# Queries by token tile, scores and exponentials by PSUM bank, new orders in every queue, and feed-forward weights stored unit by unit

**Profile.** One profiled execution on the slowest core, in us unless ns is written; L12 is line 12 of the kernel. 1 busy time (PEld: TensorE's weight loads), 2 busy tenths in 40 slices (PEclk: granted clock), 3 DMA queues, 4 the chain that ended last, 5 costly groups with the idle time before them and its releaser, 6 DMA issues.

```text
span 209.1 us, 2610 instructions; the slowest of 8 cores (203.6 to 209.1 us)
## 1 busy us (share of the span) xinstructions
PE 181.7 (87%) x777; PEld 104.2 (50%) x777; DVE 146.1 (70%) x222; ACT 122.2 (58%) x284; POOL 141.9 (68%) x98
## 2 busy tenths in 40 slices
PE   6329999994595998929899999999999999999991
PEld 6329574432374867619443544355444544444440
DVE  0433589948878889778888999868977988452022
ACT  2022532759999598969485578665955775641000
POOL 1333007968878997849999486999997699845000
PEclk9955799888666799995598889999888998889998
DMA  5999998100007980896455882226659255555214
GB/s 118 290 330 365 331 341 194 52 0 3 0 6 134 290 176 2 187 200 116 94 110 151 200 235 67 53 52 129 121 40 208 56 100 94 110 100 100 50 39 163
DMA packets 54581, 28.27 MB, mean 135 GB/s; under 512 B 50779, under 2 KB 50907, under 8 KB 54056
## 3 DMA queue, kind: packets, MB, share of 16 engines
q1 hardware_dynamic: 54280, 28.11, 56.8%
q10 hardware_dynamic: 288, 0.00, 0.1%
HBM read 14.48 MB, written 1.05 MB: 74 GB/s over the span
## 4 chain that ended last, share of the span: by engine, by line
PE 63%; DMA 11%; ACT 9%; POOL 6%; issue 5%; DVE 3%; SPq 1%; ACTq 0%; DVEq 0%; POOLq 0%
PE tp L892 23%; PE sc L906 11%; PE tp L812 7%; DMA dnT<-in_wkT 6%; PE tp L879 4%; PE tp L906 4%; POOL half L472 4%; PE sc L802 3%; ACT probs L1062 3%; DMA gu<-half 3%; POOL w_raw L280 3%; PE tp L774 3%; DMA xT<-half 2%; PE tp L864 2%; PE sc L848 2%
## 5 line engine op out<-in xcount | busy, mean ns | idle before, releaser
L892 PE MATMUL tp<-gu,xT 128*128 128x512 f16 (+1 forms) x288 | 63.0, 384 | 0.3 <-DMA xT<-half 0.3
L472 POOL TENSOR_TENSOR half<-w_raw,half 128x1024 f16<-128x1024 f32 (+1 forms) x23 | 47.1, 2051 | 13.2 <-ACT half L468 13.2
L257 POOL TENSOR_TENSOR w_raw<-w_raw,w_rec 128x1024 f32<-128x1024 f32 (+1 forms) x17 | 31.8, 1883 | 24.5 <-DVE w_rec L252 24.4
L892 PEld LDWEIGHTS tp<-gu,xT 128*128 128x128 f16 x288 | 29.3, 102 | 33.5 <-issue 17.0
L268 DVE SCALAR_TENSOR_TENSOR w_raw<-sq,w_raw 128x1024 f32<-128x1024 f32 (+1 forms) x23 | 26.8, 1167 | 6.7 <-ACT sq L263 6.6
L468 ACT ACTIVATE half<-w_raw 128x1024 f16<-128x1024 f32 (+1 forms) x23 | 23.6, 1024 | 10.1 <-POOL w_raw L280 5.5
L263 ACT ACTIVATE sq<-w_raw 128x1024 f32<-128x1024 f32 (+1 forms) x23 | 23.1, 1002 | 7.3 <-DVE w_raw L274 4.8
L906 PE MATMUL sc<-dnT,gu 128*128 128x512 f16 x99 | 24.3, 403 | 0.0
L280 POOL TENSOR_TENSOR w_raw<-w_raw,w_amax 128x1024 f32<-128x1024 f32 (+1 forms) x12 | 22.3, 1860 | 0.4 <-DVE w_raw L274 0.3
L227 DVE TENSOR_REDUCE w_amax<-w_raw 128x64 f32<-128x1024 f32 (+1 forms) x17 | 19.5, 1170 | 3.9 <-DMA w_raw<-in_ffn_w 3.9
L274 DVE SCALAR_TENSOR_TENSOR w_raw<-sq,w_raw 128x1024 f32<-128x1024 f32 (+1 forms) x16 | 18.3, 1143 | 0.3
(11 more groups left out here) (110 smaller groups left out, 267.6 us busy)
## 6 DMA issues: line engine op xcount, KB each, us to landing
w_raw<-in_ffn_w SPq DMA_DIRECT2D x16, 512.0 KB, 15.7
x_res<-in_x SPq DMA_DIRECT2D x2, 512.0 KB, 6.9
dnT<-in_wkT SPq DMA_DIRECT2D x1, 1024.0 KB, 11.9
dnT<-in_wvT SPq DMA_DIRECT2D x1, 1024.0 KB, 14.6
gu<-in_wqT SPq DMA_DIRECT2D x1, 1024.0 KB, 16.1
wo<-in_woT SPq DMA_DIRECT2D x1, 1024.0 KB, 7.6
out<-x_res SPq DMA_DIRECT2D x4, 256.0 KB, 2.3
gu<-half SPq DMA_TRANSPOSE x17, 4.5
```

What stands on the lines that cost most here:

```text
L257: nc.gpsimd.tensor_tensor(blocks(u.values[n]), blocks(u.values[n]), per_block(u.rec[n]), ALU.mult) \
L472: engine.tensor_tensor(halves_of(kind, n, 1), whole_of(kind, n), halves_of(kind, n, 0), ALU.subtract) \
L892: last = nc.tensor.matmul(bank_of(name)[:, 0:width], yT[:, a, c, t * P:(t + 1) * P], gu[:, units_[0]:units_[-1] + 1, :, w, c * P:(c + 1) * P],
```

**Timings so far.**

| | us |
|---|---|
| median of 3 runs | 211.37 |
| lowest, highest | 209.05, 212.10 |
| the profiled execution | 210.94 |
| its span (slowest core; the others from 203.6) | 209.1 |
| TensorE busy (share of the span) | 181.7 (87%) |
| VectorE busy | 146.1 (70%) |
| GpSimd busy | 141.9 (68%) |
| ScalarE busy | 122.2 (58%) |

**Reference program.**

```python
def attention(q, k, v, ...):
    qh = _split_heads(q @ w_q.T + b_q)
    kh = _split_heads(k @ w_k.T + b_k)
    vh = _split_heads(v @ w_v.T + b_v)
    scores = jnp.einsum('bhsd,bhtd->bhst', qh, kh) / jnp.sqrt(jnp.float32(d_k))
    attn = jax.nn.softmax(scores, axis=-1)
    out = jnp.einsum('bhst,bhtd->bhsd', attn, vh)
    ...
    return concat @ w_o.T + b_o

def fp4_quant_dequant(x):
    xb = x.reshape(shape[:-1] + (shape[-1] // 16, 16))
    scale = jnp.maximum(jnp.max(jnp.abs(xb), axis=-1, keepdims=True) / 6.0, 1e-12)
    idx = jnp.searchsorted(_MID, jnp.abs(xb / scale))
    return (_GRID[idx] * jnp.sign(xb) * scale).reshape(shape)

x = x + attention(_layernorm(x), ctx, ctx, ...)
y = _layernorm(x)
h = jax.nn.silu(fp4(y) @ fp4(w_gate).T) * (fp4(y) @ fp4(w_up).T)
x = x + fp4(h) @ fp4(w_down).T
```

**Change tried.**

- `queries` takes a token tile (all 4 groups of channels, 128 columns each) in place of a group (all tokens, 512 columns). The copy with bias moves from ScalarE to VectorE and takes one tile.
- `scores`, `scores_max` and `exps` take a tile and one of its three banks; the turn of the exponentials waits only for the banks that it reads, as does the next tile's `scores`.
- The queue's loads begin with a feed-forward unit, and units lie between the attention weights. The orders of nearly all calls on all engines are new.
- The feed-forward weights lie in HBM so that the 128 rows of a unit follow each other; before, a unit's rows were 33 pieces of 2 KB apart.

```diff
-            def queries(g):
+            def queries(e):
                 pe.wait_ge(ld_wq, 16)
-                for e in range(TILES):
-                    wait_copied(pe, ("x", e))
-                next_bank(("q", g))
-                for c in range(KC):
-                    last = nc.tensor.matmul(bank_of(("q", g))[:, :], wq[:, c, g * P:(g + 1) * P], xT[:, c, :],
-                                            start=(c == 0), stop=(c == KC - 1))
+                wait_copied(pe, ("x", e))
+                next_bank(("q", e))
+                for g in range(GROUPS):
+                    for c in range(KC):
+                        last = nc.tensor.matmul(bank_of(("q", e))[:, g * P:(g + 1) * P], wq[:, c, g * P:(g + 1) * P],
+                                                xT[:, c, e * P:(e + 1) * P], start=(c == 0), stop=(c == KC - 1))
                 last.then_inc(turned, 1)
...
-            def scores(e):
+            def scores(e, bank):
                 if e == 0:
-                    for g in range(GROUPS):
-                        wait_copied(pe, ("q", g))
-                    pe.wait_ge(spread_copied, len(CHUNKS))
+                    pe.wait_ge(k_copied, KEY_STEPS)
+                    if bank < 2:
+                        pe.wait_ge(spread_copied, (3, len(CHUNKS))[bank])
                 else:
-                    pe.wait_ge(exp_done, e)
...
+                    pe.wait_ge(exp_done, nth("exps", e - 1, bank))
+                wait_copied(pe, ("q", e))
...
-            def exps(e):
+            def exps(e, bank):
...
-                act.wait_ge(smax_done, 2 * e + 2)
-                for h in range(HEADS):
+                act.wait_ge(smax_done, nth("scores_max", e, bank))
+                for h in bank_heads(bank):
...
+            def copy_queries(e):
+                dve.wait_ge(bq_ready, 1)
+                wait_turned(dve, ("q", e))
+                nc.vector.scalar_tensor_tensor(qT[:, :, e * P:(e + 1) * P],
+                                               bank_of(("q", e))[:, :].rearrange("p (g t) -> p g t", g=GROUPS),
+                                               float(DH) ** -0.5, bq_scaled[:, :].unsqueeze(2).to_broadcast([P, GROUPS, P]),
+                                               ALU.mult, ALU.add).then_inc(free[FILL["q", e][0]], 1)
...
-                sp.dma_start(w_units.values[u], ffn_w[:, pieces[0]:pieces[-1] + 1, :]
-                             .rearrange("p a b -> p (a b)")).then_inc(ld_w[u], 16)
+                sp.dma_start(w_units.values[u], ffn_w[pieces[0] * P * D:(pieces[-1] + 1) * P * D]
+                             .rearrange("(p n) -> p n", p=P)).then_inc(ld_w[u], 16)
...
+            load_u(0)
+            load_x(1)
+            load_u(1)
             load_ctx()
-            load_x(1)
             load_x(0)
             load_wk()
-            load_u(0)
+            load_u(2)
+            load_u(3)
+            load_bo()
+            load_wq()
+            load_bv()
+            load_u(4)
+            load_u(9)
             load_wv()
-            load_bv()
...
```

TensorE's queue in attention, its first part after the change:

```diff
             warm()
+            turn_x(2)
+            turn_x(3)
             product_k()
-            turn_x(3)
+            turn_largest(0)
             turn_x(0)
+            turn_x(1)
+            spread_largest(0)
+            queries(0)
+            queries(3)
+            scores(0, 2)
             product_v()
-            turn_x(1)
-            turn_x(2)
+            queries(1)
+            turn_probs(0, 1, 1)
             spread_v()
-            queries(0)
-            queries(1)
+            scores(1, 2)
             queries(2)
-            queries(3)
-            turn_largest(0)
-            spread_largest(0)
-            scores(0)
+            scores(0, 1)
             turn_largest(1)
+            scores(0, 0)
             spread_largest(1)
...
```

More of the change, by code:

```diff
@@ L53, with bank_heads @@
 CHUNK_HEADS = [range(at // CTX, (at + w - 1) // CTX + 1) for at, w in CHUNKS]
-SCORE_PARTS = []
-for g in range(GROUPS):
-    own = range(g * HG, (g + 1) * HG)
-    SCORE_PARTS.append([(b, min(part), len(part)) for b in range(SBANKS)
-                        if (part := [h for h in own if h // PER_BANK == b])])
+def bank_heads(bank):
+    return range(bank * PER_BANK, min((bank + 1) * PER_BANK, HEADS))
+SCORE_PARTS = [[(g, min(part), len(part)) for g in range(GROUPS)
+                if (part := [h for h in bank_heads(bank) if h // HG == g])] for bank in range(SBANKS)]
+FILL_BANKS = {(half, f): sorted({(half * HALF * CTX + col) // CTX // PER_BANK
+                                 for at, w in FILLS[f] for col in (at, at + w - 1)})
+              for half in range(2) for f in range(2)}
 ROUND_K = 2.0 ** 23 / 12.0
@@ L113 @@
          for i, (name, slot) in enumerate(SILU_ORDER)}
-LAST_QUERIES = max((("q", g) for g in range(GROUPS)), key=lambda name: FILL[name][2])
+LAST_QUERIES = max((("q", e) for e in range(TILES)), key=lambda name: FILL[name][2])
 SEQUENCE = {
[L119 to L125, removed]
+    "add_bias": (3, 1, 2, 0),
+    "add_residual": (2, 1, 3, 0),
+    "down": ((0, 1), (0, 0), (0, 2), (0, 3), (4, 1), (4, 3), (1, 3), (4, 0), (4, 2), (1, 1), (1, 2), (1, 0),
+        (2, 2), (2, 3), (2, 0), (2, 1), (3, 2), (3, 0), (3, 1), (3, 3), (5, 2), (5, 1), (5, 3), (5, 0)),
+    "exps": ((0, 2), (1, 2), (0, 1), (0, 0), (1, 1), (1, 0), (2, 0), (2, 2), (2, 1), (3, 0), (3, 2), (3, 1)),
+    "h_bound": (0, 4, 1, 2, 5, 3),
+    "h_factors": (0, 4, 1, 2, 5, 3),
@@ L126 @@
     "h_high": (0, 4, 1, 2, 3, 5),
-    "h_inverse": (0, 4, 1, 2, 3, 5),
+    "h_inverse": (0, 4, 1, 2, 5, 3),
     "h_low": (0, 4, 1, 2, 3, 5),
[L129 to L133, removed]
+    "h_maxima": (0, 4, 1, 2, 5, 3),
+    "h_over_scale": (0, 4, 1, 2, 5, 3),
+    "h_round": (0, 4, 1, 2, 5, 3),
+    "h_rounded": (0, 4, 1, 2, 5, 3),
+    "h_squares": (0, 4, 1, 2, 5, 3),
@@ L152 @@
     "x_statistics": (1, 0),
[L153 to L156, removed]
+    "y_bound": (0, 1, 2, 3),
+    "y_factors": (0, 1, 2, 3),
+    "y_high": (0, 1, 2, 3),
+    "y_inverse": (0, 1, 2, 3),
     "y_layernorm": (0, 1, 2, 3),
[L158 to L159 removed]
+    "y_low": (0, 1, 2, 3),
+    "y_maxima": (0, 1, 2, 3),
     "y_minus_mean": (0, 1, 2, 3),
[L161 removed]
+    "y_over_scale": (0, 1, 2, 3),
     "y_root": (0, 1, 2, 3),
[L163 to L165 removed]
+    "y_round": (0, 1, 2, 3),
+    "y_rounded": (0, 1, 2, 3),
+    "y_squares": (0, 1, 2, 3),
     "y_statistics": (0, 1, 2, 3),
[L167 removed]
+    "y_times_scale": (0, 1, 2, 3),
 }
@@ L483, in program, with probs_of @@
         down_bank = [*(sc[:, t, :] for t in range(SBANKS)), bank_of(("d", 3))[:, :]]
+        def probs_of(e, bank):
+            heads = bank_heads(bank)
+            return probs[:, e % 2, heads[0] * CTX:(heads[-1] + 1) * CTX]
         def group_amax(k):
@@ L673, in _ @@
             identity()
+            constants()
             x_root(1)
-            constants()
+            w_over_scale(0)
+            w_over_scale(1)
             x_root(0)
[L677 to L684, removed]
+            add_bias(3)
             w_over_scale(2)
             w_over_scale(3)
+            w_times_scale(1)
+            add_bias(1)
             w_times_scale(0)
-            w_over_scale(6)
-            w_over_scale(9)
+            w_over_scale(4)
             w_low(0)
[L691 to L697, removed]
+            add_bias(2)
             w_low(1)
             w_times_scale(3)
+            w_over_scale(8)
+            w_low(3)
+            add_bias(0)
+            w_over_scale(5)
+            w_over_scale(7)
+            w_low(2)
+            w_over_scale(9)
+            w_over_scale(10)
+            w_times_scale(4)
+            w_low(8)
+            w_times_scale(7)
+            w_low(4)
             w_low(7)
-            add_bias(2)
-            add_bias(3)
             y_root(0)
-            w_low(3)
+            w_over_scale(6)
+            w_times_scale(10)
             w_low(5)
+            y_over_scale(0)
             y_root(1)
-            y_over_scale(0)
-            w_times_scale(10)
             w_over_scale(13)
+            y_times_scale(0)
+            y_low(0)
             w_low(10)
             y_over_scale(1)
-            y_times_scale(0)
             w_times_scale(9)
-            y_low(0)
+            y_root(2)
+            w_low(9)
             y_times_scale(1)
-            w_low(9)
+            w_over_scale(16)
             y_low(1)
-            w_over_scale(16)
-            y_root(2)
             w_times_scale(6)
@@ L953, in _ @@
-            scores(3)
-            turn_probs(2, 0, 1)
-            turn_probs(2, 0, 0)
-            turn_att(1)
+            scores(3, 0)
+            turn_probs(2, 1, 1)
+            scores(3, 1)
+            turn_att(1)
+            turn_probs(2, 0, 0)
+            turn_probs(2, 0, 1)
+            scores(3, 2)
+            turn_probs(2, 1, 0)
+            out_product(1)
+            turn_probs(3, 0, 0)
+            weigh_values(2, 0)
             weigh_values(2, 1)
-            weigh_values(2, 0)
@@ L972, in _ @@
```

(319 more changed lines are left out.)

394 lines of the change are left out of this document (147 added, 247 removed), and 46 rows, old and new, of tables (FILL_ORDER, HALF_ORDER, SILU_ORDER, SQUARE_ORDER).

**Effect.** Change in run time: -7.1%.

| | before | after |
|---|---|---|
| median, us | 211.35 (4 runs) | 195.18 (4 runs) |
| lowest, highest | 209.05, 212.10 | 194.52, 196.33 |
| ratio | | 0.929, 95% interval 0.918 to 0.941 |
| the profiled execution; its span | 210.94; 209.1 | 196.33; 194.3 |

What follows compares the result with a forecast made beforehand. TensorE was taken to bound the kernel through the gate, up and down products. Costs of 8 us against gains of 8 us idle time and 2 us clock gave net -2 us: 209.5 us, range 204.0 to 214.5.

Steps and rivals of the forecast that it cites:

- sum of costs of 8 us: Ahead of the gate products: about 6.5 us more TensorE work for the narrower query product, plus later key weights.
- gains of 10: Ahead of the gate products: 8 of TensorE's 11.9 idle us would go, and 2 us come from a better clock.
- the early start of the line: Weight preparation on GpSimd, ahead of the gate products: would start some 10 us earlier; no separate saving given.
- TensorE's idle time: Idle 7.49 us from 50 to 70 us and 4.40 from 90 to 110; 8 of the 11.9 us expected to go.
- queries: Query product cut from 32 records, 15.4 us, to 128 narrow ones, 20 to 24 us; about 6.5 us more on TensorE.
- clock: TensorE ahead of the gate products: 12.51 busy us at 0.66 would take 9.4 at 0.88; a gain of 2 us.
- The key weights: Loaded behind two feed-forward units, they would land 3 us later; two earlier turns of x give back about 1.5.
- The layout in HBM: Unit-by-unit feed-forward weights in HBM: counted as nothing, as transfers already run at a share of 0.99.
- TensorE stays the limit: Gate, up and down products: TensorE bounds the kernel, busy 20.00 of 20.00 us; the change touches only their order.

**Why the prediction was wrong.**

The prediction was 209.5 us (204.0 to 214.5), by a sum of costs of 8 us and gains of 10. Measured were 195.2 us beside 211.4, a gain of 16.2 us in place of 2.

**The main cause.** The preparation line of the feed-forward weights (their steps through VectorE, ScalarE and GpSimd) and the attention share the in-order queues of ScalarE and VectorE, so neither can go forward far without the other. The change lets the line start early (units loaded among the attention weights, steps on them ahead in the queues: GpSimd's first low half of a unit, the fp16 remainder that ends the steps on it, at 37.9 us in place of 59.1) and cuts the softmax fine enough to go in between. The first gate product came 15.7 us earlier (94.4 in place of 110.1), which is nearly all of the gain.

What the runs show of this (on chips where the kernel before takes 204 to 205 us and the changed one 193.4):

- The attention hangs on the line. With 12.07 us of empty work put on GpSimd at 52 us the changed kernel took 10.0 us more, 203.4 for 193.4, and TensorE stood 6.10 us in the attention, behind a step on weights in ScalarE's queue.
- An early line alone does not do it. With the softmax in one block again the changed kernel made its first low half as early (39.4 us), and took 204.6 us in one execution, where the kernel before takes 204.7.
- Nor does one part alone bring the gain to the kernel before: the split softmax in the old queues gave 0.9 us, and three units loaded ahead of the value weights made it 1.9% slower (0.8 to 2.9%).
- The new queues need the new loads: with the old load order the changed kernel took 210.3 us.

How the gain divides among the parts is not shown. The one block also stood later in the queues, the old load order held up the attention as much as the line (the key product started 16.9 us later, the kernel took 16.9 us more), and neither the queries by tile nor the new queue orders were put into the kernel before by themselves.

**The step that failed: the early start of the line had no term in the sum.** "GpSimd starts on weights some 10 us earlier" stood in the prediction, with no price. The prediction counted TensorE's idle time (11.9 us between 50 and 70 and between 90 and 110 us), let 8 of it go by a guess, and priced queries and clock beside it. Measured over the whole stretch ahead of the first gate product, in us:

| term | forecast | measured |
|---|---|---|
| TensorE's idle time, the later key weights included | -6.5 | -9.9 |
| queries | +6.5 | +2.0 |
| TensorE's other busy time (the clock) | -2 | -7.8 |
| sum | -2 | -15.7 |

All three missed on the same side, the clock by most. GpSimd's side of the same stretch says it in one piece: in the kernel before it was idle 12.64 us at a stretch and made its first low half at 59 us, and by 40 us it had done 13.6 us of work; in the changed kernel 22.6, or 9.0 us more. A line of work that could start 20 us sooner was waiting there, and the attention beside it.

**The queries were costed too dear.** Forecast: 20 to 24 us for 128 narrow records, 6.5 more than the wide form. Measured: 17.4, 2.0 more. The step that failed was the clock at which the cost of a narrow record was read from the key product, 0.22 us each. The prediction took the clock of the window from 15 to 30 us, 0.72. Over the key product itself, 14.15 to 21.20 us, the clock was 0.50:

```profile
14.15:21.20 7.05, 7.05 (x33) 7.05 (x34) 1.77 (x2) 1.82 (x4) 1.93 (x1) 0.50 1.02 361
```

0.22 us at half the clock is 0.11 us at the full one, and that is what the last 32 query records took: 3.57 us for 32, or 0.112 each. Divided by 0.88, the clock that the forecast assumed, 0.11 gives 16 us for all 128. Fewer moving columns do not make a record shorter: in the kernel before, at the full clock, 20 records of 66 columns took 2.42 us, or 0.12 each.

```profile
82.90 2.42 PE L864 MATMUL tp<-v_chunk,pT 124*128 124x66 f32 x20
```

The Trainium skill, "TensorE: Matmul & The Clock Gate", section "LDWEIGHTS (loading the stationary operand)", gives the load of P columns as P ÷ 1.2 ns, by estimate 107 ns for 128. A record of 0.112 us at the full clock is near that; that the load sets it is not shown.

**The clock was sized too small.** Forecast were 2 us. Ahead of the gate products TensorE was busy 5.8 us less in spite of 2.0 us more of queries, so 7.8 us less for the other work, at a mean clock of 0.87 in place of 0.80. By itself the clock may be worth little there: when idle matmuls held it at 0.95 from 50 to 60 us in the kernel before, where it had been 0.65, that kernel took 205.5 us beside 204.7, 0.4% more. From 60 to 70 us it stayed at 0.66, so a better clock over the whole stretch was not tried. While TensorE waits for ScalarE and GpSimd, busy time that the clock saves turns into more waiting; so it is not to be added to idle time saved as if the two were independent.

**What was right.** The key weights came 2.3 us later (forecast 3). The layout in HBM counted as nothing, and with the old layout alone the median undisturbed core took 188 us, as with the new one. TensorE stays the limit from the first gate product on: 94.45 us busy of 94.7 before, 91.6 of 95.5 after. There the change gains nothing, and on the chips of the experiments it loses: 92.0 us, beside 89.1 in the kernel before with only the softmax split by bank.

**What to carry to other kernels.**

Where two lines of work share in-order queues, ask first when each line starts and which engine it runs full from there on; a long idle stretch of an engine that is 68% busy over the span, as GpSimd's 12.64 us here, may matter more than the waits of the busiest engine. Load order, piece size and queue order have to move together: here the finer pieces alone gave 0.9 us, earlier loads alone lost 1.9%, and the new queues under the old load order lost 2.8%. And to carry a duration from one place to another, read the clock over that very instruction, not over a wide window.

**What the runs showed of the hardware.**

- Narrow fp32 matmuls with a weight load for each cost little: 128 records of 128 columns took 17.4 us, 32 records of 512 columns 15.4, for the same product. On the chips of the experiments, both at the full clock, it was 14.9 against 13.95.
- Ahead of its first product with weights or x TensorE waits 5.9 to 7.9 us (26.85 with the old load order), and in every trace the granted clock is 0.50 (1.2 of 2.4 GHz) throughout the key product that follows, in the kernel before as in the changed one. The key product took 7.08 us at it in every trace but one (6.95). The Trainium skill, "TensorE: Matmul & The Clock Gate", section "What's actually happening", has the same two levels, with the lower as the one of an idle array.
- The gain differs by chip: 7.1% where the kernel before ran its gate and down products at a mean clock of 0.91 (the changed one at 0.95), and 5.6% on a chip of the experiments, where the changed kernel ran them at 0.98 (and on another the kernel before with the split softmax at 1.00).
- The rate of the loads varies from core to core. From 20 to 30 us it was 265 to 373 GB/s over the 8 cores of the changed kernel and 331 to 346 in the kernel before, at a DMA share of 0.95 or more in both. With the old layout alone it was 246 to 366, with the old load order alone 335 to 352: the order of the loads goes with it, the layout does not.
